# Propagating pairs 4 and 5 of a graph-convolution scorer singly instead of as one group

## The edit

Pairs 4 and 5, one group before, become two groups. Their propagations no longer stand together ahead of the scores of pairs 3 and 4: the order is now pair 4's propagation, pair 3's scores, pair 5's propagation, pair 4's scores, pair 6's propagation, pair 5's scores. A list, BANKS, now says which PSUM bank a group uses, since the groups no longer alternate to the end, and each wait for a bank goes by that list. ScalarE's order follows.

```diff
--- before.py
+++ after.py
@@ -34,7 +34,8 @@
     WIDE = ITEMS // 3
     EARLY, LATE = 4, TILES - 2
     LOADS = [(0, 1), (1, 1), (2, 1), (3, 1), (4, 2), (6, 2), (8, 2)] + [(t, 1) for t in range(10, TILES)]
-    GROUPS = [(0,), (1,), (2, 3), (4, 5), (6,), (7,)]
+    GROUPS = [(0,), (1,), (2, 3), (4,), (5,), (6,), (7,)]
+    BANKS = [0, 1, 0, 1, 0, 1, 1]
     FLOOR = 1e-8
 
     R_dram = ratings.rearrange("(p t) i -> p t i", p=P)
@@ -46,7 +47,7 @@
     def column_of(j):
 
         g = group_of[j]
-        before = sum(len(GROUPS[k]) for k in range(g % 2, g, 2))
+        before = sum(len(GROUPS[k]) for k in range(g) if BANKS[k] == BANKS[g])
         return (before + GROUPS[g].index(j)) * P
 
     def load_of(t):
@@ -180,7 +181,7 @@
                 at = column_of(first)
                 act.wait_ge(s_U_mm, g + 1)
                 nc.scalar.copy(U[:, first:first + k, :],
-                               PB[B_U[g % 2]][:, at:at + k * P].rearrange("p (j u) -> p j u", u=P)).then_inc(s_U, 1)
+                               PB[B_U[BANKS[g]]][:, at:at + k * P].rearrange("p (j u) -> p j u", u=P)).then_inc(s_U, 1)
 
             def evict(j, x):
                 n = 2 * j + x
@@ -200,15 +201,12 @@
             for j in (1, 2):
                 evict(j, 0)
                 evict(j, 1)
-            propagated(3)
-            for j in (3, 4):
+            for j in (3, 4, 5):
+                propagated(j)
                 evict(j, 0)
                 evict(j, 1)
-            propagated(4)
-            evict(5, 0)
-            evict(5, 1)
             evict(6, 0)
-            propagated(5)
+            propagated(6)
             evict(6, 1)
             evict(7, 0)
             evict(7, 1)
@@ -417,16 +415,16 @@
                     pe.wait_ge(s_Q, 2 * j + 2)
                 else:
                     pe.wait_ge(s_QP, 1)
-                nc.tensor.matmul(PB[B_U[group_of[j] % 2]][:, column_of(j):column_of(j) + P],
+                nc.tensor.matmul(PB[B_U[BANKS[group_of[j]]]][:, column_of(j):column_of(j) + P],
                                  Q[:, 2 * j:2 * j + 2, :].rearrange("p s h -> p (s h)"), ident,
                                  start=(j < 2), stop=False, is_transpose=True, skip_group_check=True)
 
             def propagate(g):
                 pairs = GROUPS[g]
                 first, k = pairs[0], len(pairs)
-                bank, at = PB[B_U[g % 2]], column_of(first)
+                bank, at = PB[B_U[BANKS[g]]], column_of(first)
                 if g >= 2:
-                    pe.wait_ge(s_U, g - 1)
+                    pe.wait_ge(s_U, 1 + max(k for k in range(g) if BANKS[k] == BANKS[g]))
                 for j in pairs:
                     if j >= 4:
                         users_own(j)
@@ -490,13 +488,11 @@
             propagate(2)
             score(1)
             score(2)
-            propagate(3)
-            score(3)
-            score(4)
-            propagate(4)
-            score(5)
+            for j in (3, 4, 5):
+                propagate(j)
+                score(j)
             score(6, (0,))
-            propagate(5)
+            propagate(6)
             score(6, (1,))
             score(7)
```

## The program it belongs to

```python
# R: ratings 2048 x 750; user_emb 2048 x 64; item_feature_matrix 750 x 128
d_u = jnp.clip(1.0 + R.sum(axis=1), 1e-08) ** (-0.5)
d_i = jnp.clip(1.0 + R.sum(axis=0), 1e-08) ** (-0.5)
item_feats = item_feature_matrix @ feat_w + feat_b
fu = d_u[:, None] * user_emb
fi = d_i[:, None] * item_feats
support_u = d_u[:, None] * (fu + R @ fi)
support_i = d_i[:, None] * (fi + R.T @ fu)
user_out = support_u @ gcn_w + gcn_b
item_out = support_i @ gcn_w + gcn_b
return user_out @ item_out.T          # 2048 x 750
```

## Where the time went without the edit

| | before |
|---|---|
| time, median of 2 runs | 58.78 us (58.58 to 58.99) |
| profiled execution, its own time | 58.21 us |
| its span | 56.1 us |
| TensorE (PE) busy | 49.8 us, 89% |
| ScalarE (ACT) busy | 26.6 us, 47% |
| VectorE (DVE) busy | 25.6 us, 46% |
| GpSimd (POOL) busy | 15.0 us, 27% |
| DMA | 19.78 MB, mean 352 GB/s |

### One profiled run, no edit

The page is one execution under the profiler, slowest core; times in us unless marked ns, Lnnn a source line. Parts: engine busy times, 40 slices in busy tenths (PEclk is TensorE's granted clock), DMA queues, the critical chain, the costliest instruction groups (busy, mean ns, idle before and its releaser), DMA issues.

```text
span 56.1 us, 1060 instructions
## 1 busy us (share of the span) xinstructions
PE 49.8 (89%) x397; PEld 26.6 (47%) x397; DVE 25.6 (46%) x43; ACT 26.6 (47%) x56; POOL 15.0 (27%) x34
## 2 busy tenths in 40 slices
PE   3999999997599999999999999999999999998000
PEld 1349484232233323344779646455656574862000
DVE  0000422059998899612549080097008807509300
ACT  4406619158999963900005270396028817529200
POOL 2000081621778778089880000000000000000000
PEclk9999999999999999999999999999999999999999
DMA  0799999999999999999999999936991499598992
GB/s 0 142 406 360 396 402 419 432 415 411 404 400 408 398 423 418 420 425 425 429 425 425 441 399 426 417 154 252 415 389 73 170 398 415 218 411 314 349 374 101
DMA packets 5476, 19.78 MB, mean 352 GB/s; under 512 B 608, under 2 KB 1504, under 8 KB 5472
## 3 DMA queue, kind: packets, MB, share of 16 engines
q1 hardware_dynamic: 5328, 19.53, 87.4%
q10 hardware_dynamic: 144, 0.19, 0.9%
HBM read 13.57 MB, written 6.14 MB: 351 GB/s over the span
## 4 chain that ended last, share of the span: by engine, by line
PE 63%; DMA 13%; SPq 6%; DVE 3%; ACT 3%; POOL 2%; issue 1%; POOLq 0%
PE PB L436 20%; PE PB L453 18%; PE PB L361 15%; DMA R<-ratings 13%; PE PB L369 6%; DVE Y L330 3%; ACT Y L175 3%; SPq L129 3%; PE PB L420 3%; PE PB L408 1%; POOL du L229 1%; SPq L138 1%; SPq L135 1%; SPq L134 1%; POOL duEW L235 1%
## 5 line engine op out<-in xcount | busy, mean ns | idle before, releaser
L175 ACT ACTIVATE Y<-R 128x750 f32<-128x750 f32 x16 | 13.1, 820 | 7.9 <-DMA R<-ratings 7.6
L330 DVE TENSOR_SCALAR Y<-PB,du 128x375 f32<-128x375 f32 x16 | 9.7, 608 | 11.9 <-PE PB L453 11.6
L361 PE MATMUL PB<-R,duEW 128*64 128x375 f32 x64 | 12.0, 491 | 0.5 <-POOL duEW L235 0.5
L436 PE MATMUL PB<-RT,Z 125*64 125x128 f32 (+1 forms) x144 | 11.5, 311 | 0.0
L188 ACT ACTIVATE Y<-PB,du 128x375 f32<-128x375 f32 x16 | 9.2, 574 | 3.1 <-PE PB L453 2.5
L436 PEld LDWEIGHTS PB<-RT,Z 125*64 125x64 f32 x144 | 8.5, 137 | 2.7 <-issue 1.0
L287 DVE TENSOR_REDUCE Y<-R 128x750 f32<-128x1500 f32 x5 | 8.4, 1711 | 0.4 <-DMA R<-ratings 0.4
L182 ACT COPY U<-PB 128x128 f32<-128x128 f32 (+1 forms) x6 | 1.8, 302 | 13.9 <-PE PB L436 13.9
L453 PE MATMUL PB<-Vo,U 64*128 64x375 f32 x32 | 6.8, 501 | 0.0
L361 PEld LDWEIGHTS PB<-R,duEW 128*64 128x64 f32 x64 | 3.8, 135 | 6.0 <-issue 3.2
L453 PE MATMUL PB<-Vs,U 64*128 64x375 f32 x32 | 6.5, 482 | 0.0
(11 more groups left out here) (41 smaller groups left out, 26.6 us busy)
## 6 DMA issues: line engine op xcount, KB each, us to landing
RT<-ratings_T SPq DMA_DIRECT2D x8, 768.0 KB, 17.6
scores<-Y SPq DMA_DIRECT2D x6, 750.0 KB, 4.2
R<-ratings SPq DMA_DIRECT2D x10, 375.0 KB, 10.7
R<-ratings SPq DMA_DIRECT2D x3, 750.0 KB, 8.8
scores<-Y SPq DMA_DIRECT2D x5, 187.5 KB, 3.2
FT<-item_feat_T SPq DMA_DIRECT2D x1, 375.0 KB, 6.1
scores<-Y SPq DMA_DIRECT2D x1, 375.0 KB, 2.5
WET<-weights_emb_T SPq DMA_DIRECT2D x1, 320.0 KB, 3.0
```

The costliest lines, as they stand in the source:

```text
L175: nc.scalar.activation(Y[:, t % 8 * ITEMS:(t % 8 + 1) * ITEMS], R[:, t, :], ACT.Identity, accum_out=rsum[:, t:t + 1]).then_inc(s_rsum, 1)
L330: nc.vector.tensor_scalar(scores_out(j, x, 1), PB[SLOTS[n % 3][1]][:, 0:HALF], du[:, 2 * j + 1:2 * j + 2], None, ALU.mult).then_inc(s_Y[1], 1)
L361: last = nc.tensor.matmul(PB[B_G][H * b:H * b + H, 0:HALF], duEW[:, t, :], R[:, t, b * HALF:(b + 1) * HALF], start=(t == 0), stop=(t == TI ...
L436: last = nc.tensor.matmul(bank[H * s:H * s + H, at:at + k * P], Z[:, c, :], RT[0:IC, first:first + k, c, s, :], start=False, stop=(c == CH ...
```

## Timing with the edit

The kernel now needs 1.1% more time.

| | before | after |
|---|---|---|
| time, median | 58.90 us (34 runs) | 59.41 us (35 runs) |
| ratio to before | 1 | 1.0106, 95% interval 1.0080 to 1.0133 |
| profiled execution: its time, its span | 58.21 us, 56.1 us | 58.96 us, 56.8 us |
| TensorE: records, busy | 397, 49.8 us | 421, 50.2 us |
| last scores start (four records in the timeline) | 50.90 us | 51.41 us |

What follows compares the result with a forecast made beforehand. The prediction took TensorE to bound the kernel, without idle time from 35.45 us to the last score. Adding 0.33 and 0.20 us, 0.53 us in all, to 58.78 us gave about 59.3 us, range 58.7 to 59.7 us.

Steps and rivals of the forecast that it cites:

- The sum: On TensorE's path, 0.33 us for propagations and transposes plus 0.20 us for scores: 0.53 us more, about 59.3 us.
- 0.33 us for two single propagations in place of a group: Pairs 4 and 5 on TensorE: two singles of 1.72 us, 3.44 us with transposes, against 3.11 us as one group.
- 0.20 us for two more units of scores beside a propagation: Score units on TensorE: 0.73 us beside a propagation, 0.63 us between scores; all four now stand beside one, 0.20 us more.
- the matmuls: Part of the 0.33 us: propagation matmuls of pairs 4 and 5, 2 x 1.46 us single against 2.74 us grouped.
- The rival of a stand: TensorE waits for a copy of U and an eviction, about 0.4 us each: 60.1 us; over 2% slower had chance 0.06.
- the last two pairs: At the kernel's end: the only pairs whose scores were said to follow directly on their own propagation, as before.
- The earlier store of pair 3: Pair 3's scores and store come 1.39 us earlier, into nearly idle DMA slices; buys nothing at the end; 58.4 us instead possible.

## Review

### Why the prediction was right

**The main cause.** The kernel is 0.5 to 0.6 us slower (medians 58.90 and 59.41 us; ratio 1.0106, 95% interval 1.0080 to 1.0133) because the change adds edges between kinds of matmuls on TensorE, which has no idle time from the propagation of pairs 2 and 3 to the last scores. The trace shows 0.53 us more there, between the start of pair 4's transpose and that of pair 6 (6.36 us after, 5.83 before), and no more on TensorE before or behind it. At an edge the step from one pair of matmuls to the next is about 0.10 us longer than within a kind: from a propagation to scores 0.21 instead of 0.11 us, after the first scores 0.42 instead of 0.32, from scores to a transpose 0.41 instead of 0.31. The change puts one more propagation, with its transpose, between scores: 0.20 us on the way from propagation to scores and 0.10 from scores to transpose; two transposes apart take 0.15 us more than two together (0.52 and 0.37 us); the first pair of a propagation steps 0.16 instead of 0.11 us, 0.05 more; and the narrower matmuls cost 0.03 (2.77 against 2.74 us). Together that is 0.53 us. A wait in the program is not the cause: with half of a wide group put behind a unit of scores, and no wait ahead of that half, the unit still took 0.83 us instead of 0.63, the 0.10 us at its end included.

The Trainium skill, "TensorEngine Tiling (Array Packing)", section "Key Properties", states that changing the tiling mode, not just the tile, drains TensorE. The three kinds here differ in the part of the array that they use (scores 64 rows by 128 columns, propagations 125 by 64, transposes 128 by 128), so the trace agrees: at the edges, and only there, the step grows, by 0.05 to 0.10 us, and the next weights' load starts only with the new matmul. The page gives no length for the drain, and how much of the growth is the drain and how much the weights that are not loaded ahead, no run here tells.

**The sum was right, 59.3 us against 59.41.** It was 0.33 us for two single propagations in place of a group and 0.20 us for two more units of scores beside a propagation, 0.53 us, and the trace shows 0.53. Both terms were read from start to start in the kernel before, where each piece already has its edges, so the sum held them without naming them. The time came out as close in part by chance: the 59.3 us started from 58.78 us, the median of two runs, which over 34 runs became 58.90.

**What the 0.33 us consist of was not said, and the names mislead.** The prediction booked 0.18 us to "the matmuls" of the propagations (2 x 1.46 against 2.74 us). A reader may take that for the price of narrow matmuls. Only 0.03 us of it is: with both wide groups done as narrow matmuls in their old places, the kernel took 59.19 us against 59.13 for the kernel before (ratio 1.0016, 0.9983 to 1.0048), and each group 2.77 us against 2.74. About 0.15 of the 0.18 us is the edges at the two ends of a propagation. The other way round, with the matmuls left wide and only one unit of scores put into the middle of a group, TensorE's path grew by 0.35 us and the ratio was 1.0114 (1.0047 to 1.0181). Nearly all of the cost is the edges, not the width.

The Trainium skill, "TensorE: Matmul & The Clock Gate", section "Wait — 56ns, not 53.3ns?", states a fixed cost of about 2.5 ns per matmul besides its columns, at the higher level of TensorE's clock, 2.4 GHz. The granted clock was 1.00 here, that level. Worked out from the page's figure as an estimate, with each pair of records taken for one matmul, 12 more steps in a group would cost 12 x 2.5 ns = 0.03 us; the measured 2.77 against 2.74 us agrees.

**The rival of a stand did not come about.** The prediction gave 60.1 us should TensorE stand for ScalarE's copy of U and an eviction, 0.4 us each, at the new changes of work. After the change TensorE has no idle time there, since another pair's scores lie between a propagation and the scores that need it. (The prediction excepted the last two pairs from that; in both kernels at least one unit of another pair lies between there too.) Such a stand is real where they do not: with pair 3's two units of scores put in the middle of the wide group, and pair 4's scores straight behind it, TensorE stood 0.47 us for the copy, and its path grew by 0.89 us, 0.54 of them by the stand.

**The earlier store of pair 3 bought nothing, as forecast.** Pair 3's scores came 1.41 us earlier (39.87 against 41.28 us) and the DMA engines moved 325 and 214 GB/s in slices in which they had moved 73 and 170, but the lull later on was still there (135 GB/s after, 218 before). The last store was issued 1.68 us after the last scores started, against 1.67 us before. With pairs 2 and 3 taken apart as well, TensorE's path grew by 0.91 us, the last store again followed the last scores by 1.67 us, and the ratio was 1.0133 (1.0082 to 1.0183).

**What stays open.** With only the two transposes put together again, TensorE's path was 0.15 us shorter than after the change, as expected, but the ratio to the kernel before fell further, to 1.0020 (0.9984 to 1.0056), below the 1.0065 that the path gives. The medians do not show such a fall, 59.28 against 59.41 us after the change; it was the kernel before that took longer in that series, 59.13 us against 58.90. In the same series the run with pair 3's two units in the middle of the wide group grew less in time than on TensorE's path too (ratio 1.0101, at most 1.0145, about 0.6 and 0.86 us, against 0.89). Why the kernel before took longer there, no trace shows. The profiled spans do not settle it: from the issue of the last store to the end of the span it was 3.55 us before, 3.75 after and 4.02 with the transposes together, one execution each.

### What to carry to other kernels

Where TensorE has no idle time, interleaving finer is paid for by the edge: count the changes between kinds of matmuls that a new order adds, and price each from the steps between starts in the trace. Here one more run of scores between propagations cost 0.35 us, and 0.50 us with a transpose ahead of the propagation. Starting some outputs earlier did not help here, since the last output was bound by TensorE and not by the stores ahead of it; the lull of the DMA engines between them and the end had said so.

### What was not expected of the hardware

How little the width mattered: halving the columns of a group's 12 matmuls, with twice the weight loads (48 of 0.14 us in place of 24), cost 0.03 us (2.77 against 2.74 us); within one kind of work the loads run beside the matmuls, whose records follow pair by pair every 0.11 us all the same. And that two transposes in a row cost 0.37 us but two apart 0.26 us each: the second of two in a row adds 0.11 us, so most of a lone transpose is edge.
